# VectorE instead of ScalarE copies three of four token fields out of PSUM

**Profiler page.** How to read it: one execution, slowest core, us unless ns; L and a number is a source line. 1 busy time by engine, 2 the same in 40 slices (tenths; PEclk the granted TensorE clock), 3 DMA queues, 4 the chain that set the end, 5 groups by cost and what they waited for, 6 DMA issues and landing times. The chain is left out here.

```text
span 383.0 us, 3908 instructions
## 1 busy us (share of the span) xinstructions
PE 316.6 (83%) x969; PEld 90.3 (24%) x970; DVE 345.6 (90%) x459; ACT 309.0 (81%) x416; POOL 235.9 (62%) x194
## 2 busy tenths in 40 slices
PE   0959649797999999999899899849896897788774
PEld 0423123222222322222222222102211222213121
DVE  4999999999966999999999999979999986998843
ACT  2499998989999585996996988998977979597540
POOL 6000000004510379799999999999899999899420
PEclk9998958969999999999999999989999999999998
DMA  8300000000056237374274282471471562100000
GB/s 300 107 2 0 0 1 0 0 2 1 0 98 148 59 62 211 81 149 127 57 178 110 59 215 71 100 190 41 80 207 43 130 151 49 43 1 0 14 15 14
DMA packets 16502, 29.83 MB, mean 78 GB/s; under 512 B 3232, under 2 KB 3232, under 8 KB 16224
## 3 DMA queue, kind: packets, MB, share of 16 engines
q1 hardware_dynamic: 16480, 29.58, 31.5%
HBM read 3.88 MB, written 0.52 MB: 12 GB/s over the span
## 5 line engine op out<-in xcount | busy, mean ns | idle before, releaser
L994 DVE TENSOR_TENSOR_SCAN turn<-bank,turn 128x512 f32<-128x512 f32 x128 | 153.1, 1207 | 9.2 <-ACT bank L1234 9.1
L1234 ACT ACTIVATE bank<-xd,neg_A 128x512 f32<-128x512 f32 x112 | 74.6, 682 | 16.5 <-DVE turn L994 15.9
L1350 POOL TENSOR_TENSOR env<-turn,env 128x512 f32<-128x512 f32 x63 | 78.9, 1274 | 6.7 <-DVE turn L994 4.1
L776 PE MATMUL bank<-env,amps 128*64 128x512 f32 x128 | 61.7, 636 | 4.3 <-DVE amps L901 4.1
L1301 POOL TENSOR_TENSOR xn<-hot,first_split 64x512 f32<-64x512 f32 x4 | 8.2, 2062 | 87.5 <-ACT first_split L1124 87.5
L974 DVE TENSOR_TENSOR turn<-bank,amps 128x512 f32<-128x512 f32 x83 | 54.9, 663 | 0.0
L1350 POOL TENSOR_TENSOR turn<-turn,amps 128x512 f32<-128x512 f32 x32 | 40.3, 1270 | 21.4 <-DVE turn L994 19.3
L1088 ACT ACTIVATE env<-xd,neg_half 128x512 f32<-128x512 f32 x64 | 40.7, 710 | 2.5 <-PE bank L776 2.4
L1004 DVE TENSOR_TENSOR env<-env,turn 128x2048 f32<-128x2048 f32 x16 | 36.1, 2283 | 6.9 <-ACT turn L1096 6.9
L1350 POOL TENSOR_TENSOR turn<-turn,env 128x512 f32<-128x512 f32 x32 | 40.1, 1275 | 0.2 <-issue 0.2
L764 PE MATMUL bank<-env,const_sb 128*32 128x512 f32 x128 | 34.2, 613 | 5.0 <-POOL env L1350 4.1
(11 more groups left out here) (196 smaller groups left out, 484.7 us busy)
## 6 DMA issues: line engine op xcount, KB each, us to landing
env<-hid SPq DMA_DIRECT2D x96, 64.0 KB, 2.0
xd<-turn SPq DMA_DIRECT2D x24, 256.0 KB, 4.7
amps<-turn SPq DMA_DIRECT2D x24, 256.0 KB, 4.7
amps<-hid SPq DMA_DIRECT2D x32, 64.0 KB, 2.5
first_rest<-turn SPq DMA_DIRECT2D x8, 256.0 KB, 4.9
ids_sb<-ids SPq DMA_DIRECT2D x1, 1024.0 KB, 6.0
pos_sb<-pos SPq DMA_DIRECT2D x1, 1024.0 KB, 10.3
xd<-first_rest SPq DMA_DIRECT2D x4, 256.0 KB, 4.9
```

Of the source, the lines that this page charges most:

```text
L776: last = mm(field_ps[b % 2][0:D, :], amps[:, j, s, :], env[:, j % RE, s, :], start=t == 0 and s == 0, stop=t == ST - 1 and s == SCALES - 1)
L994: v_.tensor_tensor_scan(state[c % RS], decay[c % RD][:, :], driven, 0.0, ALU.mult, ALU.add).then_inc(s_state, 1)
L1234: act(decay[c % RD][:, :], dt_rep[k % RP], ACT.Exp, scale=neg_A[:, v // BATCH, p:p + 1]).then_inc(s_decay, 1)
L1350: tt(hc[c % RH], state[c % RS], c_rep[k % RW], ALU.mult).then_inc(s_hc, 1)
```

**Old kernel.**

| | before |
|---|---|
| median of three runs | 385.48 us (383.0 to 387.2) |
| the profiled execution | 384.74 us, span 383.0 us |
| granted TensorE clock, mean | 0.964 |
| VectorE busy | 345.6 us (90%) |
| TensorE busy | 316.6 us (83%) |
| ScalarE busy | 309.0 us (81%) |
| GpSimd busy | 235.9 us (62%) |

**Computes.**

```python
amps = emb[ids] * sigmoid(conv3(gelu(conv2(gelu(conv1(onehot(ids)))))))        # B, S, 64
basis_total = 0
for s in range(4):
    width = abs_w * multiscale_widths[s] + 1e-05
    z = xd / width[..., None]
    basis = exp(-0.5 * z * z) * cos(phase[..., None] + TWO_PI * z)
    basis_total += basis * (amp_scale[..., None] * scale_weights[s] ** 2)
field = einsum('bsp,bsd->bpd', basis_total, amps)                              # the token stage ends here
h = field + attn(layernorm(field))      # two state scans, forward and backward, and a conv branch
h = h + ffn(layernorm(h))               # half of the positions are routed through it
```

**Patch.** The copies of the fields of batches 0, 1 and 2 leave ScalarE's order. VectorE makes them with `tensor_copy`, waiting for the same count of field matmuls: batch 0 after it has prepared tile 10, batch 1 after tile 13, and batch 2 between the products of tiles 11 and 12. The copy of batch 3 stays on ScalarE.

```diff
@@ TOKEN_ORDER (ScalarE)
-    + run("wave", 6, 7, 8) + run("field_out", 0) + run("exp_table", 3) + run("envelope", 9) + run("slot", 1)
+    + run("wave", 6, 7, 8) + run("exp_table", 3) + run("envelope", 9) + run("slot", 1)
     + run("envelope", 10) + run("slot", 3) + run("envelope", 11) + run("wave", 9, 10, 11) + run("slot", 7, 10, 11)
-    + run("field_out", 1) + run("envelope", 12, 13) + run("slot", 12) + run("envelope", 14) + run("slot", 14)
-    + run("envelope", 15) + run("wave", 12, 13, 14, 15) + run("field_out", 2))
+    + run("envelope", 12, 13) + run("slot", 12) + run("envelope", 14) + run("slot", 14)
+    + run("envelope", 15) + run("wave", 12, 13, 14, 15))
@@ DVE_ORDER (VectorE)
-    + [job for j in range(8, TILES) for job in (("multiply", j - 5), ("prepare", j))]
-    + run("multiply", 11, 12, 13, 14, 15))
+    + [job for j in range(8, 11) for job in (("multiply", j - 5), ("prepare", j))] + run("field_out", 0)
+    + [job for j in range(11, 14) for job in (("multiply", j - 5), ("prepare", j))] + run("field_out", 1)
+    + [job for j in range(14, TILES) for job in (("multiply", j - 5), ("prepare", j))]
+    + run("multiply", 11) + run("field_out", 2) + run("multiply", 12, 13, 14, 15))
@@ VectorE
+            def field_out(b):
+                ve.wait_ge(s_field, ST * (b + 1))
+                v_.tensor_copy(h1[:, b, :], field_ps[b % 2][0:D, :]).then_inc(s_h1, 1)
```

More of the change, by code:

```diff
@@ L1026, in slot @@
                     small(name, v)
-            jobs = {"prepare": prepare, "multiply": multiply, "constants": lambda _: later_constants(),
+            jobs = {"field_out": field_out, "prepare": prepare, "multiply": multiply, "constants": lambda _: later_constants(),
                     "amplitudes": lambda _: amplitudes(), "slot": slot}
```

**Effect.** Slower: a run takes 1.2% more time than it did.

| | before | changed |
|---|---|---|
| median of four runs each | 385.51 us (383.0 to 387.2) | 391.09 us (388.4 to 392.99) |
| ratio, 95% interval | | 1.0124 (1.0077 to 1.0172) |
| profiled execution, span | 384.74, 383.0 us | 392.99, 391.2 us |
| granted TensorE clock, mean | 0.964 | 0.946 |

The change made the kernel slower by 1.2%; the ratio is an estimate with an interval of its own, and the plain quotient of the two medians would be 1.0145. The execution profiled after was the slowest of its four. Two slow executions of the kernel with the third copy moved alone (462.35 and 391.57 us) are left out of its median and ratio.

What follows compares the result with a forecast made beforehand. The third copy's wait for tile 11's sums was taken to set the product of tile 12, with VectorE the bound from there: 118.15 plus 0.6 gives 118.8, 0.7 us later, so 385.5 + 0.7 = 386.2 us, range 383.8 to 388.4.

Steps and rivals of the forecast that it cites:

- That this wait decides: VectorE's third copy, before the product of tile 12, needs TensorE's sums of tile 11; that product starts at 118.8, not 118.06.
- a way to a faster result: Shorter first-field wait spares TensorE the slow stretch, ScalarE waits 1.2 us less; product of tile 12 at 117.6, about 385.0 us.
- That the first two copies cost nothing: On VectorE they push the product of tile 11 back 1.2 us, into 6.88 us of idle before the last sines.
- the 0.52 us wait: TensorE's wait for xn before the projections, ahead of tile 11's sums; claimed to go, bringing those sums 0.52 us earlier.
- 110.5 was forecast: End of TensorE's sums of tile 11, claimed near 119.25 - 0.57 - 0.52 = 118.15 us on the profile's own time.
- TensorE's waits to shrink: First-field wait shrinks about 0.7 us, first copy passes on about 0.57 us from 100 us, the 0.52 us xn wait goes.
- the path by the four last products to the drives: End of token stage: VectorE's four last products run back to back, drives and scans follow, all 0.7 us later.
- The predicted 0.7 us: Later start of the product of tile 12 (118.8 against 118.06), handed by VectorE to the end of the kernel.

**Why the prediction was wrong: its direction held, its size did not.**

The prediction was 386.2 us (383.8 to 388.4), slower than before by 0.7 us, with 0.84 on "within 1%". The measured time was 391.09 us against 385.51, slower by 1.24% (0.77 to 1.72%); in a second set of ten runs the same kernel was slower by 0.79% (0.45 to 1.14%). Times given below as "after the first compare" are counted from VectorE's first one-hot compare on the ids, since the ids arrived up to 2.1 us apart in the profiles.

**The main cause.** In VectorE's order the third copy (the field of batch 2) stands ahead of the product of tile 12, so VectorE waits for TensorE's sums of tile 11, and TensorE in turn has nothing to sum until the product of tile 12 is done. In the two profiles of the changed kernel VectorE stood idle 8.43 and 6.78 us there, and TensorE then 2.01 us. With the copy moved behind the product of tile 13, all three still on VectorE, the ratio was 0.9999 (0.9957 to 1.004): the wait costs, not the 0.68 us of copying. With the copies left as they are and only the two projections of batch 1 moved behind tile 11's sums, it was 0.9999 too (0.9968 to 1.003): the wait costs because those sums end late.

**That this wait decides: right.** The prediction named the third copy's wait for tile 11's sums as what sets the product of tile 12, and that is what both profiles of the changed kernel show. It also named a way to a faster result, with ScalarE another 1.2 us earlier. ScalarE's last sines did start 2.0 and 2.2 us earlier than before, counted from the first compare (106.40 and 106.22 against 108.39), but tile 11's sums waited for xn, which did not follow.

**That the first two copies cost nothing: wrong.** This is the first step that failed. They were taken to vanish in VectorE's 6.88 us of idle behind the product of tile 11. They do not delay VectorE there, but they shift the product of tile 11 itself, which ended 104.6 us after the first compare in place of 103.5. GpSimd's multiply that makes xn of batch 1 (the normalised field, which TensorE's projections need ahead of tile 11's sums) now fell beside it and took 3.07 us in place of 1.26. In all six profiles with the first two copies on VectorE xn was ready 1.12 to 1.13 us after that product ended, whenever GpSimd's row began, and 1.13 us after it with the third copy moved alone. The trace of before showed it as well, for xn of batch 0: 4.44 us, ending 1.13 us behind a product of VectorE.

The forecast had xn come earlier with ScalarE and the 0.52 us wait for it vanish. xn came only 0.2 us earlier than before (105.75 against 105.96), while TensorE was through with tile 10 at 103.9 and 104.2 in place of 105.5, so it waited 1.99 and 1.60 us. Tile 11 was summed 111.36 us after the first compare at full clock, where 110.5 was forecast: 0.9 us of the miss. With the third copy moved alone xn was ready at 104.95, tile 11 summed at 110.57 and the product of tile 12 started at 111.21; with all three it was 105.75, 111.36 and 112.01 in the second profile. The same step of 0.8 us runs through the whole chain: it is what the first two copies cost through xn. Scan 8 (the ninth of the loop) started at 135.63 with the third copy alone, and at 136.43 with all three and TensorE's waits filled with unused matmuls so that its clock stayed full.

The Trainium skill, page "SBUF — State Buffer", section "Who interferes with whom", says that a VectorE instruction with two inputs in SBUF contends with a GpSimd instruction that reads SBUF, over a shared pair of ports that works as an exclusive lock. The rows agree: GpSimd's end is tied to the end of VectorE's product, 1.12 us behind it. That the ports are the reason is read from these rows; no run here sets it apart from another.

**The clock: left out.** This is the second step that failed, and the larger one. The sum took TensorE's waits to shrink and priced all matmuls at the pace of the profile. In the first profile the granted clock fell to 0.64 behind the wait for xn and to 0.59 behind the wait for product 12, that is, to 1.2 GHz for a part of those stretches. The projections and tile 11 took 7.28 us in place of 5.64, tiles 12 and 13 took 8.75 in place of 7.05: 3.3 us. In the second profile there was one such fall, 1.7 us. TensorE had waited 2.0 us ahead of each of these three falls. With matmuls put into the waits the clock stayed at 1.00, and scan 8 started 1.2 us earlier than in the second profile and 2.9 us earlier than in the first. In the times this shows less surely: ratio 1.0052 (1.0022 to 1.0082) with the waits filled, 1.0079 (1.0045 to 1.0114) without, on the same chip; the intervals overlap. Among the ten executions without the filling, the two with the highest mean clock (0.965) took 387.3 and 387.7 us, the two with the lowest (0.946 and 0.950) 391.9 us each. The Trainium skill, page "TensorE: Matmul & The Clock Gate", section "What's actually happening", says that the array's clock is set by how busy it has been recently, and that one kernel had different numbers of matmuls at the lower clock from run to run. The traces agree: the same kernel had one fall here in one profile and two in the other.

**How the delay reaches the loop.** The prediction counted only the path by the four last products to the drives. There is a second one: ScalarE copies the field of batch 3 among its first decays, and waits for the sums of tile 15. Before the change the copy waited 1.50 us and held up no scan up to scan 8; in both profiles of the change the copy waited 3.19 us, and a scan then waited for its decay, so that scan 8 started 14.95 us behind the first scan in place of 13.70. So the slow matmuls, not only the late product, hold the loop. By the same path the kernel with the third copy back on ScalarE gained little: product 12 started 2.5 us earlier than before and scan 8 only 1.0.

**The sum of it.** Counted from the first compare, and against the one profile of before, scan 8 started 1.6 us late at full clock, as in the kernel with the waits filled (0.8 from the third copy's wait and 0.8 from the first two through xn), 2.8 us late in the second profile and 4.5 us in the first. That is 0.4%, 0.7% and 1.2% of the time; the ratios measured for these were 1.0052, 1.0079 and 1.0124. The likeness is in part chance, as the ratios are of all runs and the profiles single executions: the second is of the fastest of its ten runs, only 0.64 us above the median of before beside it, and the first of the slowest of its four. The predicted 0.7 us was close to the first term alone, and that is chance too: the profile of before had ScalarE's last sines 1.5 us later than the profile with the third copy moved alone, in which ScalarE had the same jobs up to them. Against the two kernels with early sines and no such wait (the third copy back on ScalarE, or behind the product of tile 13), whose scan 8 started at 133.9, the third copy's wait is worth about 1.7 us, which is an estimate: 135.63 - 133.9.

**The loop behind.** From scan 8 to the end the two profiles of the same changed kernel took 242.2 and 239.5 us, and before 240.5. So the 1.7 us by which the first was longer than before is no mark of the change. It goes with the clock: in the three profiles with about 7 us at the lower clock behind scan 8 this stretch took 239.2 to 240.5 us, in the five with 15 to 16 us it took 241.4 to 242.5.

**What stays open.** With the third copy back on ScalarE the ratio was 1.0032 (1.0004 to 1.0059), although its token stage brought scan 8 1.0 us earlier. Its stretch behind scan 8 was 2.0 us longer than that of before, with about 15 us at the lower clock in place of 7. Over its ten runs the mean clock was 0.957, over the 31 of before beside it 0.961; whether its order of jobs brings the lower clock about was not tried. What share of executions gets one fall of the clock behind these waits, two or none is not known either.

**What to carry to other kernels.**

Slack behind a job on one engine is not slack for what that job holds up elsewhere: follow its own consumers, and the engines it may block, before calling a delay free. When an engine waits for another ahead of work that the other needs next, both stand still in turn; put the wait behind that work, as behind the product of tile 13 here, where the same copy cost nothing. In this kernel an idle stretch of TensorE of 2 us had 1.6 to 1.7 us of slower matmuls behind it in three cases and none in a fourth: price it as a chance, not as a sure cost. And check the profile of before for slow stretches of its own before subtracting from it.

**What the runs showed of the hardware that was not expected.**

GpSimd's multiply of 64x512 f32 took 1.26 us alone in the kernel before and 3.07 to 3.59 us beside VectorE's product of 128x2048 f32, and ended 1.12 to 1.13 us behind that product in every profile in which they met in full. A wait of 2.01 us on TensorE was followed by a lower granted clock in both profiles of the changed kernel (8.75 us for two tiles), while behind a wait of the same 2.01 us with the third copy moved alone the clock stayed full (7.05 us for two tiles). Each of these is one execution.
